# First products of a macaron layer taken from x before the layer norm, with weights centred on chip

### What does this kernel compute?

```python
x = x + 0.5 * ffn(layernorm(x))
x = x + attention(layernorm(x))      # 16 heads of 8, rotary embedding, softmax
x = x + 0.5 * ffn(layernorm(x))

def ffn(x):
    gf = global_net(x.mean(tokens))  # 128 -> 64 -> 32 -> 1, gelu, gelu, sigmoid
    out = x
    for _ in range(3):
        tf = coupling_net(out)       # 128 -> 128 -> 64 -> 32 -> 1, three gelus, sigmoid
        coupling = 0.1 + adaptive_range * (0.7 * gf + 0.3 * tf - 0.5) * 2.0
        out = out + coupling * twist(out)   # [o_r, o_i, p_r, p_i] -> [p_r, -p_i, -o_r, o_i]
    return out
```

### What does the change do?

The layer norm is (x - mean) * rstd. The mean is taken out by the weights: `center` is the identity minus 1/128, and `center` times a weight is built once on the chip. The products are taken from x as it is, and rstd, one factor per token, is applied behind: to z and u as they leave PSUM, to the rotary tables, and to v. Layer 1 of the first cycle is no longer a product of its own; it is the transposed z, as in the other cycles. The mean over tokens becomes a matmul of x with rstd. The normalised x remains for the state that GpSimd updates. The bias b1 moves to the first gelu of every cycle, so the row `b1row` is no longer loaded; g1 now lies ahead of w2. GpSimd runs the last twists after both halves' second state. Warm-up matmuls are placed anew.

```diff
-WARM = (9, 2, 1), 9, (2, 3, 2, 11), 6
-START_WARM = 3, 4
+WARM = 8, (3, 4, 1), (2, 3, 2), 6
+START_WARM = 2, 1, 3
...
 (GpSimd)
+            nc.gpsimd.memset(minus_share[:], -1.0 / D)
...
                 for a in range(2):
                     state(n, 1, a, out2, tw1, out1, "out2_done")
+                for a in range(2):
                     pool.wait_ge(s(f"out2_done{a}"), n + 1)
                     twist(tw2, out2, a, "tw2_done", w("half_sign"))
...
 (VectorE)
+            def scaled(dst, src, t):
+                return nc.vector.tensor_scalar(dst[:, t], src, rstd[:, t:t + 1], None, ALU.mult)
             def take_z(n, a):
+                dve.wait_ge(s(f"ln_rstd{a}"), 2 * n + 1)
                 for k in range(HALF_T):
-                    dve.wait_ge(s(f"zu_ready{a}"), HALF_T * n + k + 1)
-                    last = nc.vector.tensor_tensor(zb[:, HALF_T * a + k], first_layer(a)[:, k, 0], w("b1row"), ALU.add)
+                    dve.wait_ge(s(f"z_ready{a}"), HALF_T * n + k + 1)
+                    scaled(z[0], first_layer(a)[:, k, 0], HALF_T * a + k).then_inc(s(f"z_done{a}"), 1)
+            def take_u(n, a):
+                for k in range(HALF_T):
+                    dve.wait_ge(s(f"u_ready{a}"), HALF_T * n + k + 1)
+                    last = scaled(u[0], first_layer(a)[:, k, 1], HALF_T * a + k)
+                last.then_inc(s(f"us_done{a}"), 1)
+            def take_mean(n):
+                dve.wait_ge(s("gm_ready"), n + 1)
+                nc.vector.tensor_copy(gm[:], ps[:, GLOBAL, MEAN_COL:MEAN_COL + 1]).then_inc(s("gm_done"), 1)
...
             def feed_forward(n):
-                for a in range(2):
-                    sum_tokens(n, a)
+                if n == 0:
+                    normalise(0, 0, xs[0])
+                take_z(n, 0)
                 if n == 0:
+                    dve.wait_ge(s("cg_ready"), 1)
+                    nc.vector.tensor_copy(centered[:, 2 * D:2 * D + 64], ps[:, WARM_BANK, 2 * D:2 * D + 64]).then_inc(s("cg_done"), 1)
+                take_z(n, 1)
+                take_mean(n)
+                if n:
+                    normalise(2, 0, xs[2])
+                normalise(2 * n, 1, xs[2 * n])
+                take_u(n, 0)
...
+            def scale_tables(a):
+                dve.wait_ge(s(f"ln_rstd{a}"), 2)
+                by_tile = lambda v: v.rearrange("p (n t c) -> p n t c", n=2, t=T)[:, :, tiles(a)]
+                rows = rstd[:, tiles(a)].unsqueeze(1).unsqueeze(3).to_broadcast([P, 2, HALF_T, 4 * DH // 2])
+                nc.vector.tensor_tensor(by_tile(token_cos[:]), by_tile(lg("cos")), rows, ALU.mult)
+                nc.vector.tensor_tensor(by_tile(token_sin[:]), by_tile(lg("sin")), rows, ALU.mult).then_inc(s("tables_ready"), 1)
...
-            residual(0)
-            dve.wait_ge(s("y2_done"), 1)
-            token_stats(2, 0, xs[2])
...
+            for a in range(2):
+                residual(a)
+            for a in range(2):
+                dve.wait_ge(s("y2_done"), a + 1)
+                moments(2, a, xs[2])
...
 (ScalarE)
+                if n == 0:
+                    act.wait_ge(s("small_in"), 16)
+                    nc.scalar.activation(center[:], w("ident"), ACT.Identity, bias=minus_share[:]).then_inc(s("center_ready"), 1)
+                    take_xT(0, 0)
+                    act.wait_ge(s("cz_ready"), 1)
+                    copy(centered[:, 0:D], ps[:, WARM_BANK, 0:D]).then_inc(s("cz_done"), 1)
+                    take_xT(0, 1)
+                    act.wait_ge(s("cu_ready"), 1)
+                    copy(centered[:, D:2 * D], ps[:, WARM_BANK, D:2 * D]).then_inc(s("cu_done"), 1)
...
-            copy(vst[:, :, :, 0:DH].rearrange("p t h d -> p (t h) d"),
-                 ps[:, V_BANK, :].rearrange("p (n d) -> p n d", d=DH)).then_inc(s("v_done"), 1)
+            for t in range(T):
+                last = nc.scalar.activation(vst[:, t, :, 0:DH], ps[:, V_BANK, P * t:P * t + P].rearrange("p (h d) -> p h d", d=DH),
+                                            ACT.Copy, scale=rstd[:, t:t + 1])
+            last.then_inc(s("v_done"), 1)
...
 (TensorE)
+            def mean(n):
+                for t in range(T):
+                    pe.wait_ge(s(f"ln_rstd{t // HALF_T}"), 2 * n + 1)
+                    last = nc.tensor.matmul(ps[:, GLOBAL, MEAN_COL:MEAN_COL + 1], xs[2 * n][:, t], rstd[:, t:t + 1],
+                                            start=(t == 0), stop=(t == T - 1))
+                last.then_inc(s("gm_ready"), 1)
+            def center_weights(name, column, width, ready):
+                nc.tensor.matmul(ps[:, WARM_BANK, column:column + width], center[:], w(name), start=True, stop=True).then_inc(s(ready), 1)
...
+            def first_cycle():
+                transpose_half(0, 0)
+                pe.wait_ge(s("center_ready"), 1)
+                center_weights("w1", 0, D, "cz_ready")
+                transpose_half(0, 1)
+                product_z(0, 0)
+                pe.wait_ge(s("w1t_ready"), 1)
+                center_weights("w1t", D, D, "cu_ready")
+                mean(0)
+                turn_half(0, 0, 0)
+                product_z(0, 1)
+                pe.wait_ge(s("rest_in"), 16)
+                pe.wait_ge(s("cu_done"), 1)
+                center_weights("g1", 2 * D, 64, "cg_ready")
+                global1(0)
+                layer2(0, 0)
+                turn_half(0, 0, 1)
+                global2(0)
+                product_u(0, 0, 0)
+                layer3(0, 0)
+                global3(0)
+                layer2(0, 1)
+                layer4(0, 0)
+                product_u(0, 0, 1)
+                layer3(0, 1)
+                product_u(0, 1, 0)
+                product_u(0, 1, 1)
+                layer4(0, 1)
+            def fourth_cycle():
+                keep_warm(START_WARM[0], P)
+                transpose_half(2, 0)
+                keep_warm(START_WARM[1], P)
+                transpose_half(2, 1)
+                keep_warm(START_WARM[2], P)
+                product_z(1, 0)
+                product_z(1, 1)
+                turn_half(1, 0, 0)
+                mean(1)
+                product_u(1, 0, 0)
+                turn_half(1, 0, 1)
+                layer2(CYCLES, 0)
+                global1(1)
...
```

More of the change, by code:

```diff
@@ L95 @@
 SMALL = [("ident", 128), ("w1", 128), ("w1t", 128), ("rowsign", 1), ("ar", 1), ("gb3", 1), ("b1", 1), ("b2", 1), ("b3", 1),
-         ("gb1", 1), ("gb2", 1), ("w2", 64), ("g1", 64), ("w3", 64), ("g2", 32), ("w4", 2), ("g3", 128), ("b1row", 128),
+         ("gb1", 1), ("gb2", 1), ("g1", 64), ("w2", 64), ("w3", 64), ("g2", 32), ("w4", 2), ("g3", 128),
          ("sign", 128), ("half_sign", 128)]
@@ L116, in macaron_kernel @@
         CHAIN, ZU, GLOBAL, WARM_BANK = (0, 1), (2, 5), 4, 7
+        MEAN_COL, CENTERED_COL = 8, P
         QK_BANKS, V_BANK = (5, 6), 7
@@ L139, in macaron_kernel @@
         var, rstd, minus_half = sb("var", [P, T]), sb("rstd", [P, T]), sb("minus_half", [P, T])
+        minus_share = sb("minus_share", [P, 1])
         xT = sb("xT", [P, 2, HS])
-        z = [None] + [sb(f"z{i}", [P, T, D]) for i in (1, 2)]
-        us, zb = sb("us", [P, T, D]), sb("zb", [P, T, D])
+        z = [sb(f"z{i}", [P, T, D]) for i in range(3)]
+        u = [sb(f"u{i}", [P, T, D]) for i in range(2)]
         h1, h2, h3 = sb("h1", [P, 2, HS]), sb("h2", [P, 2, P]), sb("h3", [65, 2, P])
         cc = sb("cc", [P, 3, 2, 2])
-        gm, gh1, gh2, gth = sb("gm", [P, 2]), sb("gh1", [64, 1]), sb("gh2", [32, 1]), sb("gth", [P, 1])
+        gm, gh1, gh2, gth = sb("gm", [P, 1]), sb("gh1", [64, 1]), sb("gh2", [32, 1]), sb("gth", [P, 1])
         s0 = sb("s0", [P, HALF_T])
@@ L148, in macaron_kernel @@
         w1both = smalls[:, sw["w1"].start:sw["w1t"].stop]
+        center, centered, centered_qkv = sb("center", [P, P]), sb("centered", [P, 2 * D + 64]), sb("centered_qkv", [P, 3 * D])
+        token_cos, token_sin = sb("token_cos", [P, BLOCK]), sb("token_sin", [P, BLOCK])
         ident_bf = sb("ident_bf", [P, P], BF16)
@@ L187, in macaron_kernel @@
         for a in range(2):
-            for name in ("ln_stats ln_mv ln_var ln_rstd xn_done xT_ready xT_done gm_done L1_ready h1_done L2_ready h2_done L3_ready "
-                         "h3_done L4_ready th_done zu_ready zb_done us_done c_done z_done u_done out1_done out2_done state_mul "
+            for name in ("ln_stats ln_mv ln_var ln_rstd xn_done xT_ready xT_done L1_ready h1_done L2_ready h2_done L3_ready "
+                         "h3_done L4_ready th_done z_ready u_ready us_done c_done z_done u_done out1_done out2_done state_mul "
                          "tx_done tw1_done tw2_done acc_done y_done").split():
@@ L232, in rotate @@
         def rotate(engine, queue, quarter, src):
-            table = lambda name: lg(name).unsqueeze(1).to_broadcast([P, 2, BLOCK])
+            table = lambda name: {"cos": token_cos, "sin": token_sin}[name][:].unsqueeze(1).to_broadcast([P, 2, BLOCK])
```

(162 more changed lines are left out.)

22 lines of the change are left out of this document (2 added, 20 removed).

### What does the profiler show before the change?

The page is one execution under the profiler, slowest core; times in us unless marked ns, Lnnn a source line. Parts: engine busy times, 40 slices in busy tenths (PEclk is TensorE's granted clock), DMA queues, the critical chain, the costliest instruction groups (busy, mean ns, idle before and its releaser), DMA issues.

```text
span 112.4 us, 2059 instructions; the slowest of 8 cores (111.7 to 112.4 us)
## 1 busy us (share of the span) xinstructions
PE 99.8 (89%) x747; PEld 48.8 (43%) x751; DVE 76.5 (68%) x184; ACT 71.6 (64%) x158; POOL 45.4 (40%) x92
## 2 busy tenths in 40 slices
PE   5959999976979598899899999999999999999980
PEld 2335766634823333333224332213434735576650
DVE  4672497295649979998999889794503395179652
ACT  4126464752184289999999998989977504645550
POOL 8361299933059999940101010100000037049980
PEclk9999999999999999999999999999999999999997
DMA  2942000000000000000000000000000000000002
GB/s 79 134 113 114 0 0 6 3 0 0 0 0 6 6 0 0 0 0 0 0 0 6 0 0 0 6 0 0 0 0 6 0 0 0 0 0 9 0 0 93
DMA packets 1018, 1.63 MB, mean 14 GB/s; under 512 B 112, under 2 KB 752, under 8 KB 1008
## 3 DMA queue, kind: packets, MB, share of 16 engines
q1 hardware_dynamic: 720, 0.99, 3.3%
q10 hardware_dynamic: 288, 0.51, 2.1%
HBM read 1.23 MB, written 0.26 MB: 13 GB/s over the span
## 4 chain that ended last, share of the span: by engine, by line
PE 38%; POOL 20%; ACT 15%; DVE 14%; DMA 5%; issue 4%; SPq 0%; DVEq 0%; POOLq 0%
PE ps L936 12%; ACT probs L708 9%; PE ps L920 6%; POOL out L302 5%; DMA smalls<-small 5%; POOL tw L291 5%; POOL out L299 4%; DVE nmax L534 4%; PE ps L898 3%; ACT qkst L591 3%; PE ps L871 3%; PE ps L754 2%; DVE x L454 2%; PE ps L741 2%; PE ps L731 2%
## 5 line engine op out<-in xcount | busy, mean ns | idle before, releaser
L534 DVE TENSOR_REDUCE nmax<-ps 128x2 f32<-128x1024 f32 x32 | 37.5, 1218 | 4.0 <-PE ps L898 4.0
L708 ACT ACTIVATE probs<-ps 128x512 f32<-128x512 f32 x64 | 33.6, 612 | 3.0 <-PE ps L920 2.8
L731 PE MATMUL ps<-warm 128*128 128x128 bf16 (+1 forms) x147 | 25.4, 298 | 1.3 <-POOL warm L278 1.1
L920 PE MATMUL ps<-qmst,qkst 64*128 64x512 bf16 x64 | 17.5, 381 | 0.7 <-ACT qmst L591 0.2
L936 PE MATMUL ps<-probs,vst 128*32 128x512 f32 (+1 forms) x160 | 16.9, 516 | 0.2
L731 PEld LDWEIGHTS ps<-warm 128*128 128x128 bf16 x151 | 12.7, 106 | 9.5 <-issue 4.2
L898 PE MATMUL ps<-qkst 64*128 64x512 bf16 x64 | 13.3, 382 | 1.0 <-DVE qkst L525 0.6
L283 POOL TENSOR_TENSOR rstd<-var,minus_half 128x2 f32<-128x2 f32 x6 | 4.2, 706 | 23.9 <-DVE var L383 23.8
L920 PEld LDWEIGHTS ps<-qmst,qkst 64*128 64x128 bf16 x64 | 4.9, 93 | 13.9 <-ACT probs L708 10.3
L871 PE MATMUL ps<-ident_bf,tok 128*128 128x128 bf16 x96 | 8.1, 220 | 2.4 <-POOL tok L255 1.5
L591 ACT ACTIVATE xT<-ps 128x256 f32<-128x256 f32 x6 | 2.2, 383 | 11.8 <-PE ps L736 11.8
(11 more groups left out here) (102 smaller groups left out, 153.9 us busy)
## 6 DMA issues: line engine op xcount, KB each, us to landing
larges<-large SPq DMA_DIRECT2D x1, 384.0 KB, 3.0
smalls<-small ACTq DMA_DIRECT2D x1, 369.0 KB, 6.1
out<-x SPq DMA_DIRECT2D x2, 128.0 KB, 1.8
smalls<-small SPq DMA_DIRECT2D x1, 196.0 KB, 5.8
x<-x ACTq DMA_DIRECT2D x1, 128.0 KB, 3.2
x<-x SPq DMA_DIRECT2D x1, 128.0 KB, 3.0
```

The costliest lines, as they stand in the source:

```text
L534: nc.vector.tensor_reduce(nmax[:, p, lt], ps[:, bank:bank + 2, :], AX_X, ALU.max, negate=True).then_inc(s("s_used"), 1)
L708: nc.scalar.activation(probs[:, of % SLOTS, S * at:S * at + S], ps[:, bank, :], ACT.Exp, scale=SCALE)\
L731: nc.tensor.matmul(ps[:, bank, 0:columns], warm[:, 0:P], warm[:, 0:columns], start=True, stop=True)
L920: last = nc.tensor.matmul(ps[:, bank, :], qkst[rows, p, 1, P * at:P * at + P], qmst[rows, p, :], start=True, stop=True)
```

### How fast was the old version?

| what | before |
|---|---|
| median of 3 runs | 114.41 us (114.38 to 114.62) |
| the profiled execution's own time | 114.19 us |
| span of the profiled execution, slowest core | 112.4 us (cores 111.7 to 112.4) |
| TensorE, VectorE, ScalarE, GpSimd busy | 89%, 68%, 64%, 40% |
| chain that ended last: TensorE, GpSimd, ScalarE, VectorE, DMA | 38%, 20%, 15%, 14%, 5% |

### Faster or slower?

The kernel now needs 12.4% more time.

| | before | after |
|---|---|---|
| median | 114.39 us (114.05 to 114.62) | 128.93 us (127.77 to 129.36) |
| ratio, 95% interval | | 1.124 (1.115 to 1.133) |
| the profiled execution's own time | 114.19 us | 128.50 us |
| span by core | 111.7 to 112.4 us | 118.9 to 126.7 us |
| granted TensorE clock by core | 0.992 to 1.000 | 0.890 to 0.952 |

Medians are over all runs; ratios leave out runs in which one die of the chip ran longer at a lower clock, or which lay over 1.5% above the fastest. The kernel became 12% slower, far outside the range of 109.1 to 112.4 us.

The account below looks back on a forecast made before the run. The prediction took one dependent chain at a time, not a full engine, to set the end. Its terms summed to -4.15 us, of which 3.8 was kept: 110.6 us, between 109.1 and 112.4 us.

Parts of the forecast that it names:

- The strongest way to the other side: Both feed-forward starts: less-filled TensorE falls to 1.2 GHz, chained matmuls double, giving about 115.2 us; chance of slower 0.06.
- The failed step: Whole kernel: the sum 0.9 - 0.7 - 1.65 - 2.0 - 0.7 = -4.15 us, of which 3.8 us was kept.
- Ahead of attention, 1.65 us less: Attention's start: x is turned at once, so only four table products, about 1.3 us, follow rstd; 1.65 us less.
- The last part's start, 2.0 us less: Last part: transposes and products run beside the statistics, first gelu starts near 93.2 us, narrower u products; 2.0 us less.
- The first stage, 0.9 us more: Start: added centring matmul and copy, z scaled and transposed again before the first gelu; first coupling about 0.9 us later.
- The twists, 0.7 us less, twice: End of each feed-forward part: GpSimd updates both states before the last twists; a 1.08 us pair leaves, counted 0.7 us twice.

### Why was the prediction wrong?

The main cause of the slowdown: the change moved u from PSUM to SBUF, and VectorE's next z, with two SBUF operands, then has to wait for GpSimd, which updates the state from SBUF at the same moment. One z takes 0.84 us where it took 0.35 us, sixteen times in the kernel. With u put back into PSUM alone the kernel took 121.16 us, 7.8 us less than the changed one's 128.93 us (114.39 us before the change). With u left in SBUF, and GpSimd held back until z was written, the first pair took 0.62 us without GpSimd and the next one, beside GpSimd, 1.28 us; that kernel took 123.17 us in its one run. The Trainium skill, page "SBUF — State Buffer", section "Who interferes with whom", states that a VectorE instruction with two SBUF inputs contends with a GpSimd instruction that reads SBUF; the rows here agree.

Point by point:

- **The strongest way to the other side** was the one that happened in part: the prediction had TensorE falling to 1.2 GHz, with 115.2 us as its time, and gave slower a chance of 0.06. It fell in two ways. At the start, eight warm-up matmuls in place of twelve left some cores at the lower level through the first stage: four products took 1.20 us where they took 0.68 us with the warm-up restored, and restoring it alone gave 124.49 us. From TensorE's first transpose to the first coupling it is 13.46 us on such a core and 8.73 us on a core of the same execution at the full level. In the last part, TensorE waited for z and the granted clock fell to 0.5 on all eight cores; with u in PSUM it fell on two. So the price was near for the first start alone (4.6 us above the forecast; 4.4 us came back with the old warm-up), but the chance was far too low, and the second source of waiting was missing.
- **The failed step** is the sum of what the change adds and saves: it has terms for the first stage, the twists, attention's start and the last part's start, but none for the next z and u. They were put at nothing without a reason, and cost the 7.8 us above. The prediction didn't ask in which memory their operands lie and who else reads there at that moment. The answer was at hand: in the line that makes the next z, `first_layer(a)[:, k, 1]` becomes `u[c][:, t]`, and in the trace of before z and the state update start 40 ns apart. That trace shows the conflict itself, too, with GpSimd as the one that waits (last section).
- **Ahead of attention, 1.65 us less**: right. From the last state to the first maximum it is 1.92 us less, in the changed kernel itself.
- **The last part's start, 2.0 us less**: right. From the residual to the first coupling it is 1.78 us less.
- **The first stage, 0.9 us more**: the mechanism was right and the size far too small. On a core whose clock stayed full, in the kernel with u in PSUM, the old warm-up and sixteen small warm-up matmuls in TensorE's waits, the first coupling comes at 15.06 us, 1.88 us later than before. But that core's first transpose lies earlier, too, at 6.27 us in place of 7.00 us; from there to the coupling it is 8.79 us in place of 6.18 us, so the term is 2.6 us. Of the 1.7 us that it lacks, 0.7 us shows in VectorE's order: u of both tiles of the first half is scaled ahead of the coupling, and the second of its products stands behind layer 4. VectorE waits 1.32 us for it. The tanh ends at 14.23 us, but u, a cast and a scalar come first, and the coupling follows 0.83 us behind the tanh where it followed 0.10 us behind it before (13.08 and 13.18 us). Where the rest goes no run separates.

```profile
14.40 0.36 DVE L421 TENSOR_SCALAR ps<-ps,rstd 128x128 f32<-128x128 f32 x1 [1.32 <-PE ps L792]
...
15.06 0.22 DVE L431 SCALAR_TENSOR_TENSOR cc<-ps,ar_tf,s 128x2 f32<-128x2 f32 x1
```

- **The twists, 0.7 us less, twice**: wrong. On the same core the first feed-forward takes 11.05 us from the first coupling to the last state (10.94 us before), and the last one 10.31 us (10.15 us). From the second coupling of the first half to the third it is 0.55 and 0.41 us less, so the reordering does act. In the last part 0.46 us is given back behind it, where the second half's coupling, from TensorE and ScalarE, ends last. In the first part 0.70 us is lost one cycle earlier; the matmul that centres q, k and v (0.91 us) stands there in TensorE's order, ahead of layer 4, in the place of two warm-up matmuls (the text on the change says three), but no run took it away. The pair that was priced at 1.08 us ran beside an instruction of VectorE with two SBUF operands; the two pairs ahead of it in the same chain took 0.78 us.

What is left of the sum at full clock is +1.88 + 0.11 - 1.83 - 1.77 + 0.16 = -1.45 us where the prediction had -4.15 us. That core's span is 111.0 us, where the slowest core of before had 112.4 us. The kernel as a whole kept less of it: with u in PSUM, the old warm-up and sixteen small warm-up matmuls in two waits it took 113.64 us (ratio 0.994, 0.990 to 0.998), in its best run 112.83 us, and with both waits unfilled 115.99 us. So the forecast of 110.6 us isn't reached even with the costs that it left out taken away. That filling both waits helps is shown by these runs; on which core the clock falls, and when, changes from run to run and stays open, and eleven large warm-up matmuls that the change took out ahead of the last part were put back by no run.

### What carries over to other kernels?

When a change moves an operand from PSUM to SBUF, look at which instruction then has two SBUF operands, and whether GpSimd reads SBUF at that time; here that cost 0.5 us per instruction, and 7.8 us in all, more than the change gained (1.92 and 1.78 us at the starts of attention and of the last part). Price a removed warm-up matmul by the wait that it filled, and look at the clock of every core, since the slowest core sets the time. A chain that gets shorter creates new waits on TensorE, which need filling again.

### What did the runs show of the hardware?

Beside z, GpSimd doesn't slow down: its 128x256 instructions took 0.61 and 0.73 us, and 0.62 and 0.73 us before. VectorE bears all of it there, 0.84 us for 0.35 us, although its instruction is recorded as starting 40 ns earlier. It isn't always so. In the trace of before, VectorE's acc has two SBUF operands, and is recorded as starting 40 ns ahead of a pair of GpSimd's twists. There GpSimd waits: the pair takes 1.17 us where an earlier one takes 0.78 us (first line), and acc takes 0.42 us (second and third line).

```profile
14.97 0.78 POOL L291 TENSOR_TENSOR tw<-out,smalls 128x128 f32<-128x128 f32 x2
...
21.93 0.42 DVE L445 SCALAR_TENSOR_TENSOR acc<-out,x 128x256 f32<-128x256 f32 x1 [2.05 <-POOL out L302]
21.97 1.17 POOL L291 TENSOR_TENSOR tw<-out,smalls 128x128 f32<-128x128 f32 x2
```

So the recorded starts don't tell which engine waits, and no run here shows what decides it.

In the first stage of the slowest core the granted clock reads 1.00, while four products take 1.20 us and, with the warm-up restored, 0.68 us. The 512-column warm-up matmuls at the start stand 0.42 to 0.43 us apart, the 1.2 GHz level (512 / 1.2 GHz = 0.427 us), where one takes 0.21 us at 27.53 us of the kernel before; the granted clock reads 1.00 there as well. So at the start of these traces durations show the level, and the granted clock does not.
